# A factorization tower on one core: eight fields of the first tile picked by TensorE, an order of pieces per tile, 15 pieces halved by GpSimd

### What does this kernel compute?

```python
e = jnp.stack([tbl_0[ids[:, 0]], ..., tbl_31[ids[:, 31]]], axis=1)      # 512 x 32 x 64
row, col = np.triu_indices(32, k=1)                                      # 496 pairs
z = jnp.einsum('bne,hne,bnh->bn', e[:, row], kernel, e[:, col])          # 512 x 496
h = jnp.concatenate([z, dense_ctx], axis=1)                              # 512 x 512
h = jnp.maximum(h @ W_top1 + b_top1, 0.0)                                # 512 x 512
h = jnp.maximum(h @ W_top2 + b_top2, 0.0)                                # 512 x 256
y = h @ W_top3                                                           # 512 x 1
```

### What does the change do?

The fields are put into other places (`FIELD_AT`), so that eight places (`HOT`: 1, 3, ..., 15) hold fields with tables of 1000 rows. In the first tile these eight are not gathered. Their whole tables (2.1 MB together, 1024 rows each, partition p holding rows 8p to 8p+7) come by four transfers that ScalarE issues, after one that spreads the tile's ids of those fields to all partitions (0.5 MB). VectorE compares the ids with the numbers of rows and makes matrices of 0 and 1; two TensorE matmuls per field, 128 x 256 each, pick for each sample the four rows among which the wanted one lies; VectorE masks three of them out and adds up (`hot_product`, `hot_row`). Tiles 1 to 3 gather all 32 fields as before.

Each tile has an order of its pieces of its own, and `TENSOR_STEPS` and `SCALAR_STEPS` are other tables, too. GpSimd halves 1, 2, 3 and 9 pieces of the four tiles in place of 0, 0, 0 and 3; those of tiles 0 to 2 are put among the gathers of the next tile (`HALVED_AFTER`), those of tile 3 behind all gathers. ScalarE's columns are 137, 126, 125 and 124 in place of 150, 132, 132 and 145. VectorE finishes a halved piece three pieces later instead of four. `ORDER[t][k]` replaces `ORDER[k]` everywhere.

```diff
 PART = 8
 WRAP = 15
 LAID_WRAP = 8
+G_LAG = 3
 BLOCK = 8
 NBLOCK = FIELDS // BLOCK
 GROUP = 4
-ORDER = [0, 1, 2, 3, 4, 16, 5, 17, 6, 18, 7, 19, 8, 20, 9, 21,
-         10, 22, 24, 11, 23, 12, 25, 13, 14, 15, 26, 27, 28, 29, 30, 31]
+FIELD_AT = [2, 0, 3, 1, 4, 16, 5, 17, 6, 18, 7, 20, 8, 22, 9, 26,
+            10, 11, 12, 13, 14, 15, 19, 21, 23, 24, 25, 27, 28, 29, 30, 31]
+HOT = [1, 3, 5, 7, 9, 11, 13, 15]
+HOT_ROWS = 8
+HOT_PARTS = 2
+HOT_PART = HOT_ROWS // HOT_PARTS
+HOT_RING = 5
+ORDER = [
+    [0, 1, 2, 3, 4, 18, 16, 17, 6, 7, 5, 19, 21, 8, 9, 20,
+     22, 10, 11, 23, 24, 25, 14, 15, 13, 27, 12, 26, 30, 29, 28, 31],
+    [0, 1, 16, 2, 18, 4, 3, 5, 17, 6, 19, 7, 21, 8, 9, 20,
+     22, 10, 11, 24, 25, 23, 15, 14, 12, 13, 27, 29, 30, 31, 26, 28],
+    [0, 1, 16, 2, 18, 4, 3, 5, 17, 6, 19, 7, 21, 8, 9, 20,
+     22, 10, 11, 24, 25, 23, 15, 14, 12, 13, 27, 29, 30, 31, 26, 28],
+    [1, 0, 2, 3, 4, 16, 5, 17, 6, 18, 7, 19, 21, 9, 8, 20,
+     22, 10, 11, 23, 24, 25, 13, 14, 15, 12, 27, 26, 29, 30, 31, 28],
+]
 BLOCKS = [[0, 1, 3, 4, 16, 17, 6, 18], [10, 22, 11, 23, 12, 13, 14, 15],
...
 REDUCER = [
-    "..V...V...VVVVVV..V...V...VVVVVV",
-    "..V...V...VVVVVV..V...V...VVVVVV",
-    "..V...V...VVVVVV..V...V...VVVVVV",
-    "..V...V...VVVVVV..V...V...GVGVGV",
+    "..V......VVVVVVV....VV...V.GVVVV",
+    "...V...V..VVVVVV...VG.....GVVVVV",
+    "...G...V..VVVVVG...VV.....VVVGVV",
+    "..G...G...GGVVVG....GG....VGGVVV",
 ]
 SHARE = [
-    "0090008000AAAAA9009000A000A97BA8",
-    "004000A0007D7A69009000A000AA8856",
-    "004000A0007D7A69009000A000AA8856",
-    "006000A000DAC89800C000C0009A6884",
+    "00800000099997B800007D000709B758",
+    "0005000A0095D85C0007A00000A7419B",
+    "0007000700A4C66C0009A000009840AB",
+    "0040008000D83DD70000AB0000858742",
 ]
+HALVED_AFTER = [{27: 23}, {20: 19, 26: 24}, {3: 0, 15: 15, 29: 26}, {}]
...
+        hot_here = sem("hot_here")
+        hot_table = [sem(f"hot_table{i}") for i in range(NHOT // 2)]
+        hot_step = sem("hot_step")
+        hot_picked = sem("hot_picked")
+        hot_sum = sem("hot_sum")
+        hot_prod = sem("hot_prod")
+        hot_done = sem("hot_done")
...
         def prod_of(t, k):
             return ring[:, row_number[t, k] % RING, :]
+        def hot_tables(i):
+            return ring[0:P, HOT_RING + i // 2, i % 2 * BANK:(i % 2 + 1) * BANK]
+        hot_words = emb[0:P, 1, 0:32, :].rearrange("p f e -> p (f e)").bitcast(INT32)
+        hot_all = hot_words[:, 0:NHOT * P].rearrange("p (i b) -> p i b", b=P)
+        hot_high = hot_words[:, NHOT * P:2 * NHOT * P].rearrange("p (i b) -> p i b", b=P)
+        hot_pick = qt[0:P, 1, :].rearrange("p (i h b) -> p i h b", h=HOT_PARTS, b=P)
+        def hot_tmp(i):
+            return (h1_t[:, i % 2 * 2 * P:(i % 2 + 1) * 2 * P] if i % 4 < 2 else z[:, i % 2, :]).rearrange(
+                "p (j e) -> p j e", e=EMB)
+        def hot_place(i):
+            return ps_t[:, SLOTS - 1, i % 2 * BANK:i % 2 * BANK + HOT_PART * EMB]
         def wait_emb(eng, t, g):
-            eng.wait_ge(emb_here[t % 2][g], 16 * GROUP * (t // 2 + 1))
+            places = range(GROUP * g, GROUP * g + GROUP)
+            gathers = GROUP * (t // 2 + 1) - (t % 2 == 0) * sum(f in HOT for f in places)
+            if gathers:
+                eng.wait_ge(emb_here[t % 2][g], 16 * gathers)
+            if t == 0 and any(f in HOT for f in places):
+                eng.wait_ge(hot_done, sum(f < GROUP * g + GROUP for f in HOT))
         def wait_rows(eng, t, c):
-            k = max(ORDER.index(piece) for piece in BLOCKS[c])
+            k = max(ORDER[t].index(piece) for piece in BLOCKS[c])
             eng.wait_ge(vsum_done, reduced("V", t, k))
             if reduced("G", t, k):
                 eng.wait_ge(gfinal_done, reduced("G", t, k))
...
         @block.gpsimd
         def _(pool):
             steps = [0]
+            halved = []
             def gather(t, f):
                 if t >= 2 and f == 0:
                     pool.wait_ge(mult_done, (t - 1) * NP)
+                if t == 1 and f == 0:
+                    pool.wait_ge(hot_picked, NHOT // 2)
                 pool.indirect_dma_start(
-                    emb[:, t % 2, f, :], None, tables[f],
+                    emb[:, t % 2, f, :], None, tables[FIELD_AT[f]],
                     bass.IndirectOffsetOnAxis(ap=ids_sb[:, t, f:f + 1], axis=0),
                 ).then_inc(emb_here[t % 2][f // GROUP], 16)
             def halve(t, k):
+                halved.append((t, k))
+                assert reduced("G", t, k) == len(halved)
                 pool.wait_ge(mult_done, t * NP + k + 1)
                 v = prod_of(t, k)[:, 0:rest(t, k) * EMB].rearrange("p (n e) -> p n e", e=EMB)
                 w = EMB // 2
...
             pool.wait_ge(ids_here, 16)
             for t in range(TILES):
                 for f in range(FIELDS):
-                    gather(t, f)
-                if "G" in REDUCER[t]:
-                    assert t == LAST
-            for k in range(NP):
-                if REDUCER[LAST][k] == "G":
-                    halve(LAST, k)
+                    if t or f not in HOT:
+                        gather(t, f)
+                    for k in range(NP):
+                        if t and HALVED_AFTER[t - 1].get(k) == f:
+                            halve(t - 1, k)
+            for t in range(TILES):
+                for k in range(NP):
+                    if REDUCER[t][k] == "G" and k not in HALVED_AFTER[t]:
+                        halve(t, k)
         @block.scalar
         def _(act):
...
                 act.wait_ge(tail_mm, 6)
                 act.activation(y_sb[:, LAST * P:], last_out, ACT.Copy).then_inc(tail_act, 1)
+            act.dma_start(hot_all.rearrange("p i b -> p (i b)"), hot_ids.partition_broadcast(P)).then_inc(hot_here, 16)
+            for i in range(0, NHOT, 2):
+                act.dma_start(ring[:, HOT_RING + i // 2, :], hot_in[:, i:i + 2, :].rearrange("p i c -> p (i c)")
+                              ).then_inc(hot_table[i // 2], 16)
             read_turn(0, 0)
             for t in range(TILES):
                 for k in range(NP):
...
             def sum_piece(t, k):
                 dve.wait_ge(mult_done, t * NP + k + 1)
                 src = prod_of(t, k)[:, 0:rest(t, k) * EMB].rearrange("p (n e) -> p n e", e=EMB)
-                col = zcol(k)
+                col = zcol(t, k)
                 dve.tensor_reduce(z[:, t % 2, col:col + rest(t, k)], src, AX_X, ALU.add).then_inc(vsum_done, 1)
             def finish_halved(t, k):
                 dve.wait_ge(gsum_step, HALVINGS * reduced("G", t, k))
                 src = prod_of(t, k)[:, 0:rest(t, k) * EMB].rearrange("p (n e) -> p n e", e=EMB)
-                col = zcol(k)
+                col = zcol(t, k)
                 dve.tensor_reduce(z[:, t % 2, col:col + rest(t, k)], src[:, :, 0:PART], AX_X, ALU.add).then_inc(gfinal_done, 1)
+            def hot_numbers(i):
+                dve.tensor_scalar(hot_high[:, i:i + 2, :], hot_all[:, i:i + 2, :], -HOT_PART, None,
+                                  ALU.bitwise_and).then_inc(hot_step, 1)
+            def hot_rows_of(i):
+                dve.wait_ge(hot_step, 2 + i // 2 + 1)
+                dve.tensor_tensor(
+                    hot_pick[:, i:i + 2, :, :],
+                    hot_high[:, i:i + 2, :].unsqueeze(2).to_broadcast([P, 2, HOT_PARTS, P]),
+                    hot_sb[0:P, 0:HOT_PARTS].unsqueeze(1).unsqueeze(3).to_broadcast([P, 2, HOT_PARTS, P]),
+                    ALU.is_equal).then_inc(hot_picked, 1)
+            def hot_product(i):
+                dve.wait_ge(hot_sum, i + 1)
+                if i >= 4:
+                    dve.wait_ge(hot_done, i - 3)
+                dve.tensor_tensor(
+                    hot_tmp(i), hot_place(i).rearrange("p (j e) -> p j e", e=EMB),
+                    hot_mask[:, i, :].unsqueeze(2).to_broadcast([P, HOT_PART, EMB]), ALU.mult).then_inc(hot_prod, 1)
+            def hot_row(i):
+                dve.wait_ge(hot_prod, i + 1)
+                dve.tensor_reduce(emb[:, 0, HOT[i], :], hot_tmp(i).rearrange("p j e -> p e j"),
+                                  AX_X, ALU.add).then_inc(hot_done, 1)
+            dve.wait_ge(hot_here, 32)
+            dve.wait_ge(ids_here, 16)
+            dve.tensor_scalar(hot_low[:], ids_sb[:, 0, HOT[0]:HOT[-1] + 1:2], HOT_PART - 1, None,
+                              ALU.bitwise_and).then_inc(hot_step, 1)
+            hot_numbers(0)
+            dve.wait_ge(hot_step, 1)
+            dve.tensor_tensor(hot_mask[:], hot_low[:].unsqueeze(2).to_broadcast([P, NHOT, HOT_PART]),
+                              hot_sb[:, HOT_PARTS:].unsqueeze(1).to_broadcast([P, NHOT, HOT_PART]),
+                              ALU.is_equal).then_inc(hot_step, 1)
+            hot_rows_of(0)
+            hot_numbers(2)
+            hot_numbers(4)
+            hot_rows_of(2)
+            hot_numbers(6)
+            hot_product(0)
+            hot_rows_of(4)
+            for i in range(1, NHOT):
```

(77 more changed lines are left out.)

### What does the profiler show before the change?

One profiled execution on the slowest core, in us unless ns is written; L12 is line 12 of the kernel. 1 busy time (PEld: TensorE's weight loads), 2 busy tenths in 40 slices (PEclk: granted clock), 3 DMA queues, 4 the chain that ended last, 5 costly groups with the idle time before them and its releaser, 6 DMA issues.

```text
span 234.4 us, 5693 instructions
## 1 busy us (share of the span) xinstructions
PE 194.6 (83%) x1816; PEld 111.4 (48%) x1816; DVE 173.6 (74%) x195; ACT 175.6 (75%) x1228; POOL 125.1 (53%) x141
## 2 busy tenths in 40 slices
PE   0008568978999799998999999998998999989976
PEld 0004123643366266563475556742572755723764
DVE  0000739789997948699899957898999579999901
ACT  2004245799999926999999376999997469999982
POOL 4777777777777777777774777777100000000600
PEclk9999979999999999999999999999999999999999
DMA  5999691111131111113110111311000000000000
GB/s 182 399 387 383 219 329 35 30 28 29 27 115 28 24 31 28 25 40 101 29 27 20 28 27 27 116 28 24 14 3 1 1 0 3 4 0 0 4 0 3
DMA packets 8159, 16.40 MB, mean 70 GB/s; under 512 B 3009, under 2 KB 3265, under 8 KB 8002
## 3 DMA queue, kind: packets, MB, share of 16 engines
q1 hardware_dynamic: 4034, 11.84, 13.7%
q0 software_dynamic: 4096, 4.20, 9.0%
HBM read 14.06 MB, written 0.00 MB: 60 GB/s over the span
## 4 chain that ended last, share of the span: by engine, by line
PE 52%; ACT 23%; issue 8%; POOL 6%; DVE 6%; DMA 3%; DVEq 0%; ACTq 0%
PE ps_t L539 29%; ACT ring L393 19%; POOL emb L311 6%; PE ps_q L572 5%; PE ps_z L554 5%; PE ps_q L554 4%; DVE stack L471 3%; PE ps_q L524 3%; PE ps_q L581 3%; DMA emb<-tbl,ids_sb 2%; DVE z L488 2%; ACT laid_emb L359 1%; DVE ring L479 1%; ACT h_t L367 1%; DMA ids_sb<-ids 1%
## 5 line engine op out<-in xcount | busy, mean ns | idle before, releaser
L311 POOL DMA_INDIRECT emb<-tbl,ids_sb x128 | 121.0, 945 | 43.4 <-issue 38.4
L539 PE MATMUL ps_t<-k_sb,qt 64*128 64x512 f32 (+1 forms) x512 | 128.9, 620 | 8.1 <-ACT qt L341 5.9
L393 ACT ACTIVATE ring<-ring 128x64 f32<-128x64 f32 x559 | 133.3, 244 | 2.5 <-DVE ring L479 2.5
L393 ACT ACTIVATION_READ_ACCUMULATOR ring<-ring 128x1 f32 x559 | 105.9, 190 | 0.0
L471 DVE TENSOR_TENSOR stack<-ps_t,laid_emb 128x1024 f32<-128x1024 f32 x64 | 76.7, 1216 | 38.6 <-ACT laid_emb L359 23.2
L479 DVE TENSOR_TENSOR ring<-ps_t,emb 128x1024 f32<-128x1024 f32 (+1 forms) x64 | 73.0, 1148 | 12.1 <-PE ps_t L539 10.2
L539 PEld LDWEIGHTS ps_t<-k_sb,qt 64*128 64x128 f32 x512 | 46.7, 192 | 59.4 <-issue 47.8
L554 PEld LDWEIGHTS ps_z<-ident,stack 64*128 64x128 f32 x512 | 34.6, 140 | 9.5 <-issue 7.5
L554 PE MATMUL ps_z<-ident,stack 64*128 64x64 f32 x512 | 35.2, 223 | 2.0 <-DVE stack L471 1.2
L554 PE MATMUL ps_q<-ident,stack 64*128 64x64 f32 x512 | 35.2, 223 | 0.0
L554 PEld LDWEIGHTS ps_q<-ident,stack 64*128 64x128 f32 x512 | 34.6, 140 | 0.5 <-issue 0.5
(11 more groups left out here) (36 smaller groups left out, 35.1 us busy)
## 6 DMA issues: line engine op xcount, KB each, us to landing
k_sb<-k_in SPq DMA_DIRECT2D x11, 512.0 KB, 8.5
emb<-tbl,ids_sb POOLq DMA_INDIRECT x128, 2.5
emb<-emb SPq DMA_DIRECT2D x4, 480.0 KB, 3.2
k_sb<-k_in SPq DMA_DIRECT2D x3, 448.0 KB, 16.4
w_sb<-w SPq DMA_DIRECT2D x1, 1024.0 KB
k_sb<-k_in SPq DMA_DIRECT2D x2, 480.0 KB, 13.1
w_sb<-w SPq DMA_DIRECT2D x1, 512.0 KB
ids_sb<-ids SPq DMA_DIRECT2D x1, 64.0 KB, 2.0
```

The lines of the kernel that those rows point to most:

```text
L311: pool.indirect_dma_start(emb[:, t % 2, f, :], None, tables[f], bass.IndirectOffsetOnAxis(ap=ids_sb[:, t, f:f + 1], axis=0),).then_inc(emb ...
L393: last = act.activation(src, src, ACT.Copy, accum_out=z[:, t % 2, col:col + 1])
L539: last = pe.matmul(ps_t[:, n % SLOTS, half * BANK:half * BANK + w], qt[on, t % 2, s * P:(s + 1) * P], k_sb[on, kcol[piece]:kcol[piece] + w ...
```

### How long did it take before?

| | |
|---|---|
| time, median of 3 runs | 238.19 us |
| profiled execution: its time, its span | 236.24 us, 234.4 us |
| busy: TensorE, VectorE, ScalarE, GpSimd | 194.6, 173.6, 175.6, 125.1 us |
| granted TensorE clock, mean over the span | 0.993 |
| transfers, 5 to 25 us | 383 to 406 GB/s, engines 100% busy |
| transfers, 35 to 60 us | 29 to 39 GB/s |
| TensorE busy, 60 to 75, 90 to 120, 120 to 150, 150 to 180, 180 to 200 us | 97%, 95%, 96%, 94%, 98% |
| VectorE busy, 0 to 50 us, of that sums | 19.4 us, 2.9 us |
| VectorE and ScalarE busy, 200 to 220 us | 97%, 100% |

### What happened to the run time?

The edit saved 4.9% of the run time.

The kernel after takes 225.62 us (median of 4 runs, 224.79 to 227.04) against 238.22 us: ratio on record 0.951, 95% interval 0.946 to 0.957 (the two medians alone would give 0.947). The profiled execution took 227.04 us with a span of 225.2 us. Twice more the kernel before was timed beside experiments, with medians of 236.61 and 236.15 us; of those 16 executions four took 237.9 to 238.3 us, each at a mean granted TensorE clock of 0.978, and twelve took 235.9 to 236.7 us at 0.985 to 0.993. The first runs of the kernel before (238.2 us, their clock is not on record) lie near the four, its profiled execution (236.24 us, 0.993) among the twelve, so the 12.6 us of the first comparison hold some 2 us that the spans (234.4 and 225.2 us) don't show. Run again beside the last experiment, the kernel after took 225.34 us against 236.15 us: 10.8 us less, ratio 0.953, and this is the fairer figure.

A forecast was written before the change was run, and what follows sets the result against it. It took TensorE, busy over 90% between 60 and 200 us, as the bound there, with gains only at the two ends, gathers first and ScalarE's sums last: 238.2 - 5 - 2 - 0.7 (orders) = 230.5 us, range 226.5 to 235.5 us.

The forecast's parts named there:

- 8 gathers (10 us) out of this queue: Start, tile 0: the change takes 8 gathers, 10 us at 1.25 us each, out of GpSimd's queue.
- 5 us won: Start: net gain of 5 us from the shorter gather queue, after added transfers, 16 matmuls and small VectorE operations.
- The later ones no longer starved: Start, tile 0: pieces behind the first no longer wait for gathered fields; some 5.6 us were waits before.
- The first piece 0 to 2 us later: Start: VectorE's first piece comes 0 to 2 us later than before, as the first turn needs four picked fields.
- ScalarE's single sums are the chain at the end: End, tile 3: 124 columns in place of 145, about 5 us less for ScalarE, of which 2 us show.
- 0.7 us (orders): Middle: better orders win 0.7 us in all, at most 1 us each, as TensorE is busy over 90%.

The follow-up runs named there:

- the last experiment: The kernel after, with ScalarE issuing the broadcast of ids and the four tables only once the ids for the gathers have landed: 225.41 us, ratio 0.956.

### Why was the prediction right on direction and mechanism, and which terms were off?

The prediction was 230.5 us with a range of 226.5 to 235.5 us, from three terms: 5 us at the start through a shorter gather queue, 2 us at the end through fewer ScalarE sums, 0.7 us in the middle, 7.7 us in all. The measured 225.62 us lies 0.9 us below the lower end; the ratio of 0.951 times the 238.19 us of before gives 226.6 us. The direction and the places of the gain were right. The gain was under-counted: 9.2 us by the spans, 10.8 us when both kernels were timed again; the rest of the 12.6 us is that the kernel before took 238.2 us in the first comparison and some 236 us later.

**Main cause.** The gain has two causes of about equal weight: the picks, which shorten the queue of gathers in the first tile, and the new orders, shares and reducers. With the picks alone and the old tables of orders and shares the kernel took 232.64 us, 4.0 us less than before; with the new ones alone and all rows gathered, 231.45 us, 5.2 us less; with both, 10.8 us less. So the picks are worth 4 us alone and some 6 us on top of the new tables, the new tables 5 us alone and some 7 us on top of the picks.

**Why the picks win.** In the first tile the engines wait for rows that GpSimd fetches one field per 1.25 us, and the change takes eight of the 32 fields out of that queue. Shown by putting back only the eight gathers, with the picked rows still used: the kernel took 235.76 us in place of 225.6 us, ratio to before 0.995 in place of 0.951. Four profiles with the new tables (the kernel after twice, all fields gathered, picks with the eight gathers put back) tie the queue to the time: the last gather of tile 0 is issued at 34.9, 36.0, 41.8 and 44.8 us, and the tower of tile 0 starts 41.9, 42.3, 42.2 and 41.9 us later. In the kernel without halvings it is 42.8 us, and where the last gather went out still earlier, at 32.15 us, 44.0 us: there the tie ends.

**Where the two act.** The picks act ahead of the tower of tile 0, the tables behind it: with the tables alone 1.3 us over the two middle tiles and 3.2 us at the end. They also help each other: with the old tables a last gather that goes out 6.5 us earlier moves the tower of tile 0 by 3.95 us, with the new ones 5.8 us move it by 5.7 us.

**"8 gathers (10 us) out of this queue", "5 us won".** The term was right by the first profile (4.5 us; 6.0 us in a second one), the way to it was not, so that the size came out near in part by luck: 10 us were taken out, and some 4 us came back as a cost that I had priced otherwise. With the eight gathers put back, the kernel that picks took 4.3 us more than the one that doesn't pick (235.76 and 231.45 us, both with 32 gathers in tile 0 and the new tables). The queue ended only 5.9 us earlier (35.96 in place of 41.82 us), because it also began 3.1 us later: beside the broadcast of ids and the tables, the 64 KB of ids that the gathers need took 5.11 us instead of 1.97 us. I had counted the 2.6 MB as transfers that fall into idle time of the engines, and overlooked that they stand beside the smallest and most urgent transfer. The Trainium skill says in DMA: Bandwidth & Descriptors, section Queues, rings and completion order, that each engine takes the queues it has work for in turn, packet by packet; the traces agree as far as a 64 KB transfer on one queue became 3.1 us longer beside 0.5 MB and more on another, and was short again (1.79 us) when ScalarE's transfers waited for it.

**"The later ones no longer starved".** Wrong for the pieces behind the first. ScalarE still waits for gathered rows in the first 50 us, 9.1 us in three waits (6.8 us in two in a second profile) in place of 11.8 us in three; 17 pieces are multiplied by 50 us in place of 15; and in the chain a gather issued at 25.96 us lands 5.46 us later, as one did before (21.85 us, 5.25 us): the transfers are full then, and now they stay so until 38 us. The waits of the kernel after, 0 to 50 us (us in total, times, longest):

```profile
ACT laid_emb L423 <- DMA emb<-tbl,ids_sb: 9.1, 3, 4.6
DVE hot_low L594 <- DMA hot_sb<-hot_rows: 8.0, 1, 8.0
POOL emb L370 <- DMA ids_sb<-ids: 5.7, 1, 5.7
PE ps_t L660 <- DVE stack L539: 5.0, 2, 3.4
```

In that time TensorE's granted clock also fell, to a mean of 0.66 and 0.65 of full speed in the two stretches of 5 us from 30 to 40 us; before it fell, near 32 us, TensorE had been busy for 1.5 of the 5 us from 27 us on. A mean between 0.5 and 1 is time at each of the two levels, 1.2 and 2.4 GHz. The kernel before had such a stretch too (0.66 from 30 to 35 us). A second profile of the kernel after shows less of it (0.76 and 0.89) and is 1.4 us shorter; its last gather of tile 0 went out 1.1 us earlier, so little of this is left for the clock.

**"The first piece 0 to 2 us later".** It came 1.8 us earlier (VectorE's first product at 21.44 us, 22.03 us in a second profile, in place of 23.23 us): the first turn, now of four picked and four gathered fields, comes at 17.69 us (before: 17.57 us) although the queue begins 3 us later, and VectorE then waits less for the fields behind them.

**"ScalarE's single sums are the chain at the end", 2 us.** Right, and too small: 3.2 us. The last tile has 124 sums in place of 145, at 0.24 us each 5 us less. Before, ScalarE's sums were the chain until 224.5 us, 10 us before the end; after, they are it until 202.6 us, and the last 22 us are mostly TensorE's and VectorE's. Groups from 182 us on, first before, then after (four of the 124 sums are not in this stretch):

```profile
L393 ACT ACTIVATE ring<-ring 128x64 f32<-128x64 f32 x145 | 34.5, 240 | 0.0
```

```profile
L457 ACT ACTIVATE ring<-ring 128x64 f32<-128x64 f32 x120 | 28.7, 245 | 0.5 <-DVE ring L547 0.5
L660 PE MATMUL ps_t<-k_sb,qt 64*128 64x512 f32 (+1 forms) x96 | 23.1, 595 | 0.5 <-DVE stack L539 0.4
```

The nine halvings of the last tile are not what did it: with all halvings given back to VectorE the kernel took 226.39 us, ratio 0.956, not separable from 0.951 and 0.953, and by its trace they are worth 0.9 us at the end. How the rest of the 3.2 us divides between the shares, the order of pieces and the places of the steps was not tried.

**"0.7 us (orders)".** The two middle tiles gave 1.5 us. The term rested on TensorE being busy over 90% from 60 to 200 us; from 75 to 90 us it was 88% before, and between the first layers of the towers of tiles 0 and 2 it idled 5.4 us before (97.3 us busy of 102.7) and 3.0 us after (98.3 of 101.3). Which of the new tables closed this gap was not tried.

**Is more to be had from the queue?** Not in this form. With the new transfers held back until the ids had landed, the last gather of tile 0 went out at 32.15 us in place of 34.91 us, and the time stayed (225.41 and 225.34 us). The picks came some 2 us later in that kernel, the transfers were full until some 40 us, and from 37 to 62 us ScalarE was the chain; which of these took the gain was not separated.

### What carries over to other kernels?

A queue that feeds one tile at a fixed rate is worth shortening even by detours that load every other engine, but the detour is not free: 9.8 us more of TensorE and some 12 us more of VectorE (the sum of its new groups) fell mostly where those engines idled, and with 2.6 MB of transfers they still cost 4.3 us of the 10 us that eight gathers were worth. Before large transfers are added at the start, look for the small one that the slowest queue waits for. And when parts of a change act at different places, mark a common event in both traces (here the first layer of a tower) and settle the gain ahead of, between and behind the marks; a net sum at one mark doesn't say what it would cost to take one part away.

### What did the runs show of the hardware that was not expected?

A 64 KB transfer issued at 0.74 us landed after 1.97 us when the matrices alone followed it on its queue, and after 5.11 us when half a megabyte was issued on ScalarE's queue at the same moment and 2.1 MB right behind it. Gathers of 128 rows follow each other every 1.25 us (0.94 us and 0.30 us of issue) at 390 GB/s of other transfers as at 30 GB/s; only their landing differs, 5.46 us after the issue at 25.96 us and 2.5 us in the median of the whole span.

TensorE's first 16 matmuls of 64 x 512 took 6.46 us before (from 19.34 us, the engine idle until 17.57 us) and 3.77 us after (16 in a row from 22.48 us, the engine busy with the picks since 9.54 us), although the granted clock is recorded as 1.00 in both stretches. The runs don't show why. It was not what the gain hung on: with the eight gathers put back the first eight of them took 1.99 us, the pace of the kernel after, and the kernel took 235.76 us.
